# Attention scores from two float32r parts in the two row halves of TensorE, and the mask added for two units in four quarters

## The diff under test

- q and k are split into two float32r parts instead of three bf16 parts, with three terms (high x high, low x high, high x low): 48 rows per head, and 2 rows for the maximum. The third part's ScalarE and GpSimd steps are gone.
- Heads with an even number lie in rows 0 to 63, odd ones in rows 64 to 127. The score tiles for the maxima are taken in another order, so that the two matmuls of a unit lie in opposite row halves.
- The mask is written first, for two units at once, by four bf16 matmuls of 64 x 64 in the four quarters of the array. For the second unit the mask comes from a copy with its halves swapped, which a DMA makes.
- The bursts lie at later steps. Products come every four units also in the masked stage (before: every eight).
- The maximum is split in two steps on VectorE instead of four. The block input of the self attention moves from VectorE to GpSimd. Unmasked normalising has one step less. The stacks have memory of their own (float32r), loaded by four transfers per group instead of two; two of nine loads of expert weights wait for the last output projection.

```diff
-TERMS = 6
+TERMS = 3
 ROWS = TERMS * DK
-PARTS = 3
+PARTS = 2
 KROWS = ROWS + PARTS
+SIDES = 2
+SIDE = P // SIDES
+PAIRS = HG // SIDES
+MROWS = SIDES * PARTS * PAIRS * T
 VW = 32
 E = 8
...
-        sp.dma_start(dst[0:ROWS, :, :], rows).then_inc(a.stacks[g].sem, 16)
+    for dst, src in ((a.mem.qst_in[g], a.dram["q"]), (a.mem.kst_in[g], a.dram["k"])):
+        rows = src[b, g * GW:(g + 1) * GW, :, :].rearrange("(h j r) t n -> j (r t) h n", h=PAIRS, j=SIDES)
+        for j in range(SIDES):
+            sp.dma_start(dst[j * SIDE:j * SIDE + ROWS, :, :], rows[j]).then_inc(a.stacks[g].sem, 16)
+def led_tile(v):
+    return (v % HG) ^ 1, v // HG
+def stack_of(stack, h, rows):
+    j = h % SIDES
+    return stack[j * SIDE:j * SIDE + rows, h // SIDES, :]
...
-        dve.wait_ge(a.lo.sem, a.lo.at(b, n - 1))
-        dve.scalar_tensor_tensor(mem.res[n % 2], ps[:, QK_BANK + n, :], bias_of(a, n), mem.parts[n][:, 0, :],
-                                 ALU.add, ALU.subtract).then_inc(a.r1.sem, 1)
+        dve.scalar_tensor_tensor(mem.parts[n][:, 1, :].bitcast(F32R), ps[:, QK_BANK + n, :], bias_of(a, n),
+                                 mem.parts[n][:, 0, :], ALU.add, ALU.subtract).then_inc(a.r1.sem, 1)
     def body(b, ahead):
...
-        pool.wait_ge(a.midp.sem, a.midp.at(b, n + 1))
-        pool.tensor_tensor(mem.parts[n][:, 2, :], mem.res[n % 2], mem.parts[n][:, 1, :],
-                           ALU.subtract).then_inc(a.lo.sem, 1)
     def body(b, ahead):
-        for n in range(QK):
-            if n == 0 and ahead is not None:
...
-        act.wait_ge(a.r1.sem, a.r1.at(b, n + 1))
-        act.activation(mem.parts[n][:, 1, :], mem.res[n % 2], ACT.Copy).then_inc(a.midp.sem, 1)
     def body(b, ahead, odd):
         if a.cross and ahead is None:
...
                 tokens(ahead, 1 - odd)
-            if n < QK:
-                first_part(b, n)
-            if n >= 1:
-                second_part(b, n - 1)
...
-        sp.wait_ge(a.lo.sem, a.lo.at(b, n + 1))
-        runs = ((0, 3), (3, 5), (5, 6))
-        for i, (r0, r1) in enumerate(runs):
-            if of_query(n):
-                src = mem.parts[n][:, 0:r1 - r0, :]
-            else:
-                src = mem.parts[n][:, i:i + 1, :].to_broadcast([P, r1 - r0, S])
-            sp.dma_start(out[:, r0:r1, :], src).then_inc(a.stored[n].sem, 16)
+        sp.wait_ge(a.r1.sem, a.r1.at(b, n + 1))
+        high, low = mem.parts[n][:, 0:1, :], mem.parts[n][:, 1:2, :]
+        if of_query(n):
+            sp.dma_start(out[:, 0:2, :], mem.parts[n]).then_inc(a.stored[n].sem, 16)
+            sp.dma_start(out[:, 2:3, :], high).then_inc(a.stored[n].sem, 16)
+        else:
+            sp.dma_start(out[:, 0:2, :], high.to_broadcast([P, 2, S])).then_inc(a.stored[n].sem, 16)
+            sp.dma_start(out[:, 2:3, :], low).then_inc(a.stored[n].sem, 16)
     def body(b, second):
...
-CUTS = 4
-QUOTIENT, STEPS = 3, 2
+CUTS = 2
+STEPS = 2
...
 MASK_ROUNDS = T // KEY_TILES
-NEXT_STAGE = ((3, 5), (3, 14))
+NEXT_STAGE = ((3, 8), (3, 14))
...
-LATE = 2
 AHEAD = 3
-M_STEP, TURN_STEP = 8, 12
-OUT_TURNS = (3, 5)
-OUT_TILES = ((2, 3), (2, 4), (3, 3), (3, 4))
-def before(b, n):
-    n -= DEEP
-    if n < 0:
-        b = b - 1
-        n = max(m for m in range(ROUND) if m % DEEP == (n + DEEP) % DEEP)
-    return NG * b + n // UNITS, n % UNITS
+SCHEDULE = {
+    False: (3, 8, 12, ((1, 1), (1, 4)), ((2, 1), (2, 4), (3, 1), (3, 4))),
+    True: (4, 9, 13, ((1, 1), (1, 5)), ((2, 1), (2, 5), (3, 1), (3, 5))),
+}
+def unit_of(b, g, u):
+    return ROUND * b + UNITS * g + u
...
+        tiles = slice(KEY_TILES * i, KEY_TILES * (i + 1))
+        for j in range(SIDES):
+            to, of = j * SIDE, (1 - j) * SIDE
+            sp.dma_start(mem.mbX[to:to + SIDE, b % 2, tiles, :], mem.mbT[of:of + SIDE, b % 2, tiles, :])\
+              .then_inc(a.mbX_ready[i].sem, 16)
     if a.self_block:
         sp.sem_inc(a.acc_stored.sem, a.acc_stored.lead)
+    if a.masked:
+        swap_mask(0, 0)
...
+        u, row = mem.block_in[:, 2 * k:2 * k + 2, :], mem.rows[:, a.rows + 1:a.rows + 2, :].to_broadcast([P, 2, D])
+        if b:
+            pool.wait_ge(a.x_done.sem, a.x_done.at(b - 1, k + 1))
+        for t in range(2 * k, 2 * k + 2):
+            ins = pool.tensor_scalar(mem.block_in[:, t, :], mem.x[:, b, t, :], mem.mv_in[:, b, t, 0:1],
+                                    mem.rstd_in[:, b, t:t + 1], ALU.subtract, ALU.mult)
+        ins.then_inc(a.step.sem, 1)
+        pool.wait_ge(a.step.sem, a.step.at(b, STEPS * k + 1))
+        pool.tensor_tensor(u, u, row, ALU.add).then_inc(a.step.sem, 1)
...
-        h, t = v // T, v % T
+        h, t = led_tile(v)
         if used is not None:
             pe.wait_ge(a.s_max.sem, a.s_max.at(used[0], used[1] + 1))
-        pe.matmul(ps[:, led_bank(n), :], mem.qst[g][0:ROWS, h, t * P:(t + 1) * P],
-                  mem.kst[g][0:ROWS, h, :], start=True, stop=True).then_inc(a.s_ps.sem, 1)
+        pe.matmul(ps[:, led_bank(n), :], stack_of(mem.qst[g], h, ROWS)[:, t * P:(t + 1) * P],
+                  stack_of(mem.kst[g], h, ROWS), start=True, stop=True).then_inc(a.s_ps.sem, 1)
+    def bank_free(N):
+        if N >= DEEP:
+            pe.wait_ge(a.p_exp.sem, a.p_exp.at(0, N - DEEP + 1))
+    def masks(b, g, u):
+        N, kt = unit_of(b, g, u), u // HG
+        bank_free(N + 1)
+        if g == 0 and kt % KEY_TILES == 0 and u % HG == 0:
+            pe.wait_ge(a.mbT_ready.sem, a.mbT_ready.at(b, kt // KEY_TILES + 1))
+            swapped = a.mbX_ready[kt // KEY_TILES]
+            pe.wait_ge(swapped.sem, swapped.at(b + 1))
+        for bank, mask, turned in ((ST + N % DEEP, mem.mbT, 0), (ST + (N + 1) % DEEP, mem.mbX, 1)):
+            for j in range(SIDES):
+                rows = slice(j * SIDE, (j + 1) * SIDE)
+                keys = (j ^ turned) * SIDE
+                pe.matmul(ps[keys:keys + SIDE, bank, :], mem.identb[rows, rows], mask[rows, b % 2, kt, :],
+                          start=True, stop=False)
     def transposed_scores(b, g, u, first):
-        G, kt, h = NG * b + g, u // HG, u % HG
-        if not (first and UNITS * g + u < DEEP):
-            used = before(b, UNITS * g + u)
-            pe.wait_ge(a.p_exp.sem, a.p_exp.at(used[0], used[1] + 1))
+        G, kt, h, N = NG * b + g, u // HG, u % HG, unit_of(b, g, u)
         if u == 0:
             pe.wait_ge(a.shift.sem, a.shift.at(G + 1))
-            if a.masked and g == 0:
-                pe.wait_ge(a.mbT_ready.sem, a.mbT_ready.at(b, MASK_ROUNDS))
-        out = ps[:, ST + (UNITS * g + u) % DEEP, :]
-        ins = pe.matmul(out, mem.kst[g][0:KROWS, h, kt * P:(kt + 1) * P], mem.qst[g][0:KROWS, h, :],
-                        start=True, stop=not a.masked)
-        if a.masked:
-            batch = slice(b, b + 1) if type(b) is int else bass.ds(b, 1)
-            ins = pe.matmul(out, mem.identb[:, :], mem.mbT[:, batch, kt, :].rearrange("p b n -> p (b n)"),
-                            start=False, stop=True)
-        ins.then_inc(a.st_ps.sem, 1)
-    together = 2 if a.masked else 1
-    def products(G, g, first):
-        pe.wait_ge(a.p_exp.sem, a.p_exp.at(G, HG * (first + together)))
-        if first == 0:
+        if not a.masked:
+            bank_free(N)
+        elif u % 2 == 0:
+            masks(b, g, u)
+        pe.matmul(ps[:, ST + N % DEEP, :], stack_of(mem.kst[g], h, KROWS)[:, kt * P:(kt + 1) * P],
+                  stack_of(mem.qst[g], h, KROWS), start=not a.masked, stop=True).then_inc(a.st_ps.sem, 1)
+    def products(G, g, kt):
+        pe.wait_ge(a.p_exp.sem, a.p_exp.at(G, HG * (kt + 1)))
+        if kt == 0:
             pe.wait_ge(a.vg_ready.sem, a.vg_ready.at(G, 1))
             pe.wait_ge(a.ot_sb.sem, a.ot_sb.at(G))
-        for kt in range(first, first + together):
-            for h in range(HG):
-                ins = pe.matmul(ps[h * VW:(h + 1) * VW, OB, :], mem.vg[g % 2][:, kt, h, :], mem.probs[:, kt, h, :],
-                                start=(kt == 0), stop=(kt == T - 1))
...
+                    scores(s, v, N, (0, N - DEEP + LEAD))
+                at = u + 1 - a.late
                 if at == 0 and not (first and g == 0):
-                    products(G - 1, (g - 1) % NG, T - together)
-                if at > 0 and at % (together * HG) == 0:
-                    products(G, g, at // HG - together)
-                if g == 1 and not first and u in OUT_TURNS:
-                    turn_out(b - 1, OUT_TURNS.index(u))
-                if u == M_STEP and not (last and g == NG - 1):
+                    products(G - 1, (g - 1) % NG, T - 1)
...
-        hi, mid, lo = (mparts[:, i, :, :] for i in range(PARTS))
-        dve.tensor_scalar(hi, m, -1.0, None, ALU.mult).then_inc(a.cut.sem, 1)
+        m = mem.m[:, G % 2, :, :]
+        mparts = mem.mparts[:, 0:MROWS].rearrange("p (j a u) -> p a j u", j=SIDES, a=PARTS)
+        high, low = (mparts[:, i, :, :] for i in range(PARTS))
+        dve.tensor_scalar(high.bitcast(F32R), m, -1.0, None, ALU.mult).then_inc(a.cut.sem, 1)
```

(129 more changed lines are left out.)

136 lines of the change are left out of this document (62 added, 74 removed).

## The computation

```python
x = x + _L0_xattn_ref(_layernorm(x), ctx, ctx, mask, W_Q, W_K, W_V, W_O)  # masked, no biases
x = x + _L0_ffn_ref(_layernorm(x), ...)   # layer norm, self attention, then one of 8 experts (256 -> 1024 -> 256)
x = x + _L1_xattn_ref(_layernorm(x), ctx, ctx, ...)                       # biases, no mask
x = x + _L1_ffn_ref(_layernorm(x), ...)                                   # one of 8 experts (256 -> 256)
# each attention, per head of width 16:
scores = einsum('bhqd,bhkd->bhqk', q, k) / sqrt(16)
scores = where(mask == 0, -inf, scores)   # first block only
out = einsum('bhqk,bhkd->bhqd', softmax(scores), v)   # all in float32
```

## Where the time went without the edit

| | |
|---|---|
| time, median of 3 (lowest, highest) | 1256.26 us (1252.76, 1258.04) |
| span of the profiled execution | 1261.0 us |
| TensorE matmuls busy | 1114.1 us (88%), 5578 instructions |
| VectorE busy | 834.2 us (66%) |
| ScalarE busy | 644.9 us (51%) |
| GpSimd busy | 211.6 us (17%) |
| DMA moved | 139.38 MB, mean 111 GB/s |

### Profiler output for the unedited kernel

How to read it: one execution, slowest core, us unless ns; L and a number is a source line. 1 busy time by engine, 2 the same in 40 slices (tenths; PEclk the granted TensorE clock), 3 DMA queues, 4 the chain that set the end, 5 groups by cost and what they waited for, 6 DMA issues and landing times. The chain is left out here.

```text
span 1261.0 us, 17546 instructions
## 1 busy us (share of the span) xinstructions
PE 1114.1 (88%) x5578; PEld 545.0 (43%) x5578; DVE 834.2 (66%) x2112; ACT 644.9 (51%) x1341; POOL 211.6 (17%) x273
## 2 busy tenths in 40 slices
PE   7889999999897999999859999996979999998480
PEld 4423344434452334333446666664523333335350
DVE  5877777776577898898752222225789898868622
ACT  3446666666442776767513333322437767774240
POOL 3310000000242000010211222202410010102244
PEclk9989999999998999999959999998969999999695
DMA  8963312220069334342470220103953223201154
GB/s 252 317 205 87 88 35 81 52 52 1 1 222 274 89 104 116 93 116 62 169 279 29 102 91 29 27 22 106 330 184 107 76 64 85 64 15 67 30 155 142
DMA packets 102433, 139.38 MB, mean 111 GB/s; under 512 B 10756, under 2 KB 84360, under 8 KB 100936
## 3 DMA queue, kind: packets, MB, share of 16 engines
q1 hardware_dynamic: 98264, 128.03, 33.3%
q0 software_dynamic: 4080, 10.23, 3.0%
HBM read 86.30 MB, written 52.17 MB: 110 GB/s over the span
## 5 line engine op out<-in xcount | busy, mean ns | idle before, releaser
L888 ACT ACTIVATE r<-ps 128x512 f32<-128x512 f32 x768 | 427.8, 600 | 209.4 <-PE ps L973 126.5
L377 DVE TENSOR_REDUCE m<-ps 128x1 f32<-128x512 f32 x512 | 320.7, 683 | 38.1 <-PE ps L960 38.1
L973 PE MATMUL ps<-r 99*128 99x512 bf16 x768 | 293.6, 387 | 11.5 <-ACT r L888 5.8
L960 PE MATMUL ps<-r 96*128 96x512 bf16 x720 | 282.9, 394 | 15.0 <-DVE m L377 5.0
L990 PE MATMUL ps<-r 128*32 128x512 f32 x1536 | 199.4, 606 | 5.9 <-ACT r L888 3.3
L373 DVE CUSTOM_DVE_ANT_0 r<-ps,r 128x512 bf16<-128x512 f32 x256 | 166.6, 688 | 55.2 <-PE ps L960 54.6
L973 PEld LDWEIGHTS ps<-r 99*128 99x128 bf16 x768 | 74.7, 98 | 201.6 <-ACT r L888 114.2
L960 PEld LDWEIGHTS ps<-r 96*128 96x128 bf16 x720 | 71.1, 99 | 110.1 <-DVE m L377 29.1
L864 POOL COPY r<-r 128x256 f32<-128x256 f32 x48 | 19.1, 401 | 526.6 <-PE ps L990 526.6
L977 PE MATMUL ps<-r,identb 128*128 128x512 bf16 x256 | 97.9, 382 | 0.0
L1663 DVE COPY r<-ps 128x512 f32<-128x512 f32 x46 | 31.8, 692 | 90.4 <-PE ps L1710 90.4
(11 more groups left out here) (152 smaller groups left out, 1196.8 us busy)
## 6 DMA issues: line engine op xcount, KB each, us to landing
r<-q_parts SPq DMA_DIRECT2D x48, 384.0 KB, 4.0
r<-k_parts SPq DMA_DIRECT2D x48, 384.0 KB, 5.0
k_parts<-r SPq DMA_DIRECT2D x24, 384.0 KB, 3.2
q_parts<-r SPq DMA_DIRECT2D x24, 384.0 KB, 3.2
r<-in_w SPq DMA_DIRECT2D x16, 512.0 KB, 3.5
r<-in_w SPq DMA_DIRECT2D x8, 1024.0 KB, 14.2
k_parts<-r SPq DMA_DIRECT2D x24, 256.0 KB, 3.2
q_parts<-r SPq DMA_DIRECT2D x24, 256.0 KB, 3.1
```

The lines of the kernel that those rows point to most:

```text
L377: ins = dve.tensor_reduce(out, mem.ps[:, bank, :], AX.X, ALU.max)
L888: act.activation(mem.probs[:, u // HG, u % HG, :], ps[:, ST + (UNITS * g + u) % DEEP, :], ACT.Exp, scale=SCALE).then_inc(a.p_exp.sem, 1)
L960: pe.matmul(ps[:, led_bank(n), :], mem.qst[g][0:ROWS, h, t * P:(t + 1) * P], mem.kst[g][0:ROWS, h, :], start=True, stop=True).then_inc(a.s ...
L973: ins = pe.matmul(out, mem.kst[g][0:KROWS, h, kt * P:(kt + 1) * P], mem.qst[g][0:KROWS, h, :], start=True, stop=not a.masked)
```

## A guess before measuring

The prediction took VectorE to become the bound in all three attention stages. Gains of 52 us masked, 31 us unmasked and 7 us in projections and hand-over made 90 us, 1256 to 1166 us, range 1122 to 1212.

## Timing with the edit

The kernel now needs 3.9% less time.

The kernel with the change takes 1204.87 us (median of 4, 1203.43 to 1207.72) against 1254.51 us for the kernel before on the same chip: ratio 0.9614, 95% interval 0.9589 to 0.9639, some 50 us less. The forecast was 1166 us, 90 us less.

A forecast was written before the change was run, and what follows sets the result against it.

The forecast's parts named there:

- The row halves run side by side: Score matmuls of a unit, in opposite row halves, overlap: the pair costs 0.22 us; one after the other, about 1215 us.
- The feared pace of float32: Strongest way to the other side: float32r score matmuls take two passes of 0.44 us, the kernel some 1400 us.
- what TensorE's work costs in the masked stage: Masked attention, per unit: pair 0.22 us, mask 0.11, products 0.22, together 0.55 us, below the row maximum's 0.68 us.
- held by VectorE: VectorE becomes the bound in all three attention stages, at some 0.72 us per unit; 0.81 us expected masked.
- The wait for two banks: Before a masked pair two banks must be free; with bursts of products this costs something, no separate size given.
- The unmasked stages: Self and last attention go from 0.833 to 0.77 us per unit, 31 us over 512 units, with VectorE the bound.
- Projections and hand-over: Projections lose a ScalarE pass and a GpSimd subtraction per group: 7 us in all, mostly at the hand-over to attention.

## Looking back

### Why the prediction was right in direction and its gain nearly twice too large

- **What made the kernel faster: TensorE's shorter time for scores and mask.** The kernel went from 1254.51 to 1204.87 us. With the later bursts, the four-unit products, the block input on GpSimd and the lighter normalising alone, on bf16 scores, it took 1252.05 us. With the mask added by one full matmul per unit and all else as changed, it took 1254.25 us; with the score pair in the same row half 1231.71 us. The kernel with the full mask matmul also wrote the mask for one unit at a time instead of two, so quarters and grouping are shown only together. The gain hangs on them and on the row halves, and these figures do not add up, since each part shifts what is waited for. The forecast was 1166 us, 90 us of gain where 50 came; 1204.87 us lies near the upper end of its range (1122 to 1212).

- **The row halves run side by side: right.** The trace after shows a matmul of each half starting within 0.01 us of the other. Float32r streams at about the bf16 pace: the shortest 512-column matmul was 0.386 us in float32r and 0.377 us in bf16, and where one score matmul was done twice the next one started 0.24 us later, against 0.22 us between bf16 ones. The feared pace of float32 did not come. With both matmuls of a unit in one half, the two unmasked stages grew by 20.5 us together, the masked one by 2.9, as there the two units of a pair still lie in opposite halves.

- **The failed step is a term of the sum: what TensorE's work costs in the masked stage.** The prediction put the pair at 0.22 us, the mask at 0.11 and the products at 0.22 us per unit, 0.55 us in all. The trace shows 0.34, 0.17 and 0.25: 0.76 us, where the kernel before had 0.88. Pair after pair starts 0.34 us apart, a pair on its own takes 0.43 us, and each switch to the mask or to the products costs more than the streaming of its columns. The sum of 0.55 us also left out the transposes and projections between the units. Inside the stage the pace fell from 1.015 to 0.935 us per unit instead of to 0.81. Over the whole stage it fell from 0.99 to 0.93, as the stage had not been as slow throughout as in the stretch that the forecast took, and it gave 15.4 us instead of 52. Taking the stretches' paces for those of whole stages, here and in the unmasked stages, put some 16 us into the forecast gain; with 0.81 us per unit the masked stage would have lasted 207 us, and it lasted 238.

- **Weight loads are one possible reason, argued and not tested.** A weight load of 128 columns takes 192 ns in the mean in float32r, where bf16 had 98 ns, by this row of the page before:

```profile
L973 PEld LDWEIGHTS ps<-r 99*128 99x128 bf16 x768 | 74.7, 98 | 201.6 <-ACT r L888 114.2
```

  The Trainium skill (TensorE: Matmul & The Clock Gate, Weight-path perf modes) says that the fast weight load is on for 128 weights of a type other than FP32; the two durations agree with it, if float32r counts as FP32 there. By the Trainium skill (the same page, Part 3, The mechanism) a weight load is pulled ahead of running matmuls when its row group doesn't conflict with theirs or when it goes to the background weight buffer. The trace agrees that loads can be hidden: the full-array bf16 matmuls before started 0.22 us apart, each with a load of its own. Against the reason stands that the surplus float32r score matmul, with a load of its own and in the half just used, started only 0.24 us after the one ahead of it. A fixed cost of each switch between kinds of matmul is the rival. No run separates them, so why a pair takes 0.34 us and not 0.22 stays open.

- **The masked stage isn't held by VectorE, as predicted. TensorE holds it in most pairs of units, and a chain of waits in the others.** In pairs with a burst of products TensorE is full: masks 0.34, scores 0.67, products 1.00, and the period is 2.01 us (161.47 to 163.48). It is full too in pairs with four transposes, every 1.60 us. In pairs with nothing between, or with one transpose of the maxima, the period is 1.53 us, and TensorE waits for the exponential that frees the second bank:

```profile
134.94 0.41 PE L1022 MATMUL ps<-r,identb 64*64 64x512 bf16 x4
...
135.63 0.40 PE L1033 MATMUL ps<-stacks 50*128 50x512 f32 x1
136.47 0.41 PE L1022 MATMUL ps<-r,identb 64*64 64x512 bf16 x4 [0.45 <-ACT r L932]
```

  All waits of this kind come to 10.3 us of the stage's 238, in 32 places:

```profile
PE ps L1022 <- ACT r L932: 10.3, 32, 0.7
```

  The weight-load queue waited longer, 62.7 us, but mostly while matmuls were still streaming. A surplus score matmul per two units confirms the picture: the kernel took 1225.26 us, 20 more, the pairs of 2.01 and 1.60 us became 2.24 and 1.83 us, and nearly all of those of 1.53 us stayed, the wait being filled:

```profile
142.66 0.41 PE L1025 MATMUL ps<-r,identb 64*64 64x512 bf16 x4
...
144.19 0.41 PE L1025 MATMUL ps<-r,identb 64*64 64x512 bf16 x4 [0.22 <-ACT r L932]
```

  A kernel without the mask matmuls took 1180.07 us, 25 less; there the stage gave back 0.25 of the 0.34 us taken away per two units, and what held back the rest stays open. The wait for two banks, which the prediction named as a cost, was worth 1.7 us of the stage where the masks were left out.

- **The unmasked stages: the pace right, the bound unsettled.** Predicted were 0.77 us per unit and 31 us; over the whole stages the two reached 0.77 and 0.75 us and gave 13.2 and 13.3 us. The saving is smaller than forecast because their pace before was 0.82 and 0.81 us, not the 0.833 of the stretch that the forecast took. The size came out in part by luck, for TensorE's scores and products take 0.34 + 0.25 = 0.59 us at least and not 0.44, against 0.66 before. VectorE was to be the bound. It is busy for 54.9 of 60 us, as before (54.31), for its own work per unit shrank with the time, from 0.75 to 0.69 us (54.93 / 60 x 0.757). Its maxima still waited for TensorE's score tiles, 38.5 us in the page after, and putting the pair into one half made these two stages 20.5 us longer, so TensorE's time counts there too. Which of the two holds them was not settled. Of the 26.5 us the parts other than float32r gave 9.9 us when they stood alone, in one profiled execution each.

- **Projections and hand-over: predicted 7 us, measured 6.6 us** between the masked stage and the self attention, and 2.3 us ahead of the first exponential. With bf16 scores and the rest of the change, that hand-over took 78.5 us, as before (78.6), so the 6.6 us belong to the parts with float32r. In the expert stretch nothing was gained, and the 4.8 us behind the last exponential came also with the bf16 scores (112.7 us there), so the change of the scores has no part in them.

### What to carry to other kernels

Cost small matmuls by the distance between their starts at each switch of type, shape or half, not by columns alone: here the same pair held TensorE for 0.22 us on paper, 0.34 us beside its like and 0.43 us alone. Smaller matmuls grouped by kind, such as masks in quarters for two units at once, can be worth more than the columns they save: together they decided 49 us here. When an engine gets 40% lighter on paper, ask what its neighbours wait for next: with VectorE busy for nine tenths of a stretch, only the last tenth is left to gain, unless its own work shrinks as well. And take a stage's pace from its first to its last unit, not from a stretch inside: here the stretches were 2 to 3% slower than the stages.

### What the runs showed of the hardware

- float32r matmuls of 50 and 48 rows in opposite halves start together, and a stream of such pairs keeps 0.34 us per pair; in the same half the next one started between 0.24 us (a surplus score matmul behind its like) and 0.48 us later (scores behind transposed scores).
- Four bf16 matmuls of 64 x 64 in the four quarters, 512 columns each, hold the array for 0.34 us together ahead of a pair.
- A full-array bf16 matmul between pairs holds TensorE for 0.32 us, where it held it for 0.22 us among full-array bf16 matmuls, and the pair between two of them costs 0.43 us.
- A weight load of 128 columns takes 192 ns in float32r and 98 ns in bf16, in the mean.
- A stage passes on only a part of one engine's time: 0.25 of 0.34 us taken away, 0.17 of 0.23 us added, the latter in those pairs of units in which TensorE was full.
